# A three-stage decoder layer on one core: cross attention maxima per pair of heads, transfers of halves in two parts, a new step order

## The chip, the cores and the metric

The kernel runs on one core of one Trainium2 chip. The core has five engines that run side by side and meet only at semaphores: TensorE (matmuls, called PE in the profile, its weight loads PEld), VectorE (DVE), ScalarE (ACT), GpSimd (POOL) and SyncE (SP), which here only issues transfers. The metric is the device time of one execution in microseconds (us), the median of several runs.

## What is computed

Three blocks, each followed by a residual sum and a layer norm: gated self attention over `x`, cross attention from `x` to `ctx_1024`, and a mixture of experts with a capacity. There are 32 batch items of S = 100 tokens of width D = 256; the context has M = 361 keys. The cross attention, around which the change lies, is

```python
qh = (q @ Wq.T + bq).reshape(B, QN, H, DH).transpose(0, 2, 1, 3)
kh = (k @ Wk.T + bk).reshape(B, KN, H, DH).transpose(0, 2, 1, 3)
...
qh = layernorm(qh, q_gamma, q_beta) * scale
kh = layernorm(kh, k_gamma, k_beta)
attn = jax.nn.softmax(jnp.einsum('bhqd,bhkd->bhqk', qh, kh), axis=-1)
x = jnp.einsum('bhqk,bhkd->bhqd', attn, vh)
```

with H = 16 heads of DH = 16. The softmax needs the maximum of 361 scores for each of 16 heads and 100 queries.

## The kernel before

The batch items go through a software pipeline. Iteration `n` of the main part works on six items at once, one per stage: A (self attention's projections, maxima, scores; item n+2), B (gate, residual, cross queries; n+1), K (cross keys; n+1), X (cross maxima; n), V (cross values; n), Y (cross scores and output; n-1), T (residual, router, place among the experts; n-2). `iterations` unrolls the first and last iterations and runs the middle in a loop of two iterations per pass. Behind the pipeline come eight experts, which the change leaves alone.

Each engine has a `body` that lists its steps of one iteration in an order written out by hand. An engine takes its steps strictly in that order: a step that waits holds up all steps behind it on its engine. TensorE works on PSUM in three places. `MI`, two banks, is shared by all small steps: `MISC` lists them in TensorE's order, they take the two banks in turn, and `enter` waits until the step two places earlier has left. `ST`, four banks, takes scores in the order of `SCORES`. `MX`, two banks, takes the maxima in the order of `MAXIMA`: `X0` to `X15`, one head each (`cross_maximum`, L964 to L976), and two rounds for the self attention's maxima (`self_maxima`), each of which fills both banks. A single head's maximum takes bank `n % 2`: TensorE may write it when the maximum two places earlier is read (`back=2`), so that it fills one bank while VectorE reads the other:

```python
back = 1 if MAXIMA[MAXIMA.index(f"X{n}") - 1][0] == "A" else 2
pe.wait_ge(max_read, in_order(MAXIMA, f"X{n}", it, back=back))
```

VectorE's `cross_max` reads one bank with one reduction over 361 columns. All sixteen maxima are then transposed (TensorE's `X1`), copied by ScalarE and transferred to a row of the stacked queries `Qst`, where the scores of the next iteration subtract them.

Queries and keys are split into a high and a low half of 16 bits: ScalarE makes the high half (`self_hi`, `high_q`, `high_k`), GpSimd or VectorE subtracts for the low one (`self_lo`, `query_low`, `key_low`). SP then writes the halves to DRAM (the bounce, waiting for the low half) and, once that has landed, reads them back in another layout as a stack of 96 rows. `stack_self`, `stack_keys` and `stack_queries` do both in one go, so SP stands still between the bounce and the stack. SP's order in an iteration is `load_x` (for the A of the next iteration), `load_n`, `stack_self`, `stack_keys`, `load_c`, `stack_queries`; `load_c` waits for the step V6 of the same iteration, `stack_keys` for `key_low` 1.

## Time and profile before

| | |
|---|---|
| median of 3 runs | 1565.06 us (1562.82 to 1567.44) |
| the profiled execution | 1558.71 us, span 1556.9 us |
| busy in the span | PE 1203.6 us (77%), DVE 831.7 (53%), ACT 669.1 (43%), POOL 335.0 (22%) |
| mean granted TensorE clock | 0.896 of full speed |
| bounce of the keys, load of the context | 361 KB each |
| the three transfers that stack the keys | 180.5 KB each |

The profile is of one execution, with times from the span's start. Busy shares are means over stages with different limits. What sets the time is read from the chain of waits, which goes back from the last instruction to what released each step, and from the timeline of one iteration. Instructions overlap by their drain: a start-to-start distance is less than a duration.

### The profile page before, as it was taken

To read this page: it belongs to the slowest core of one execution; us is meant where nothing else is said; L and a number is where in the kernel's file an instruction comes from. 1 tells how busy PE (TensorE), PEld (TensorE's weight loads), DVE (VectorE), ACT (ScalarE), POOL (GpSimd) and SP (SyncE) were. 2 spreads that over 40 slices of the span, in tenths; PEclk is the share of its full clock that TensorE was granted. 3 is DMA by queue.
4 is the path that set the end of the run, shared out by engine and by line. 5 is a ranking of instruction groups with operands and counts; after the bars stand their busy time and mean duration, and the time that the engine had idled before them with its cause. 6 is when DMAs were issued, how large, how long until landed. Compare 5 with 4: busy or idle time off the path is not lost.

```text
span 1556.9 us, 33968 instructions
## 1 busy us (share of the span) xinstructions
PE 1203.6 (77%) x11098; PEld 873.9 (56%) x11098; DVE 831.7 (53%) x2482; ACT 669.1 (43%) x1611; POOL 335.0 (22%) x485
## 2 busy tenths in 40 slices
PE   3577877877888888888878888888878887775886
PEld 2354555555555555555555656565555555554774
DVE  4235555555655565555556555555555555543432
ACT  0124544445545444444445544444455454532110
POOL 2111221222222222222222222222222222210111
PEclk8668999999999999999999999999999999876998
DMA  4233333333333333333333333333333333206542
GB/s 157 47 80 83 83 73 86 86 75 84 81 71 78 75 83 76 84 84 84 84 84 84 80 73 82 72 84 84 78 77 81 71 78 74 66 18 214 194 148 72
DMA packets 187012, 134.99 MB, mean 87 GB/s; under 512 B 95798, under 2 KB 182762, under 8 KB 186734
## 3 DMA queue, kind: packets, MB, share of 16 engines
q1 hardware_dynamic: 181778, 127.50, 33.5%
q0 software_dynamic: 3200, 6.61, 1.4%
q8 instruction: 29, 0.48, 0.1%
q10 hardware_dynamic: 1984, 0.23, 0.1%
q14 instruction: 21, 0.17, 0.0%
HBM read 91.06 MB, written 43.00 MB: 86 GB/s over the span
## 4 chain that ended last, share of the span: by engine, by line
PE 38%; DMA 28%; SPq 9%; issue 9%; DVE 7%; POOL 4%; ACT 4%; DVEq 0%; POOLq 0%; ACTq 0%
DMA query_halves<-Qhl 8%; DMA self_stack<-self_halves 8%; DMA self_halves<-QKhl 6%; DMA Qst<-query_halves 5%; PE MI L1006 4%; POOL QKhl L701 4%; PE MI L809 4%; SPq L574 4%; PE MX L1123 4%; PE MI L810 3%; PE MX L837 3%; PE ST L993 3%; SPq L590 3%; PE MX L843 2%; PE ST L870 2%
## 5 line engine op out<-in xcount | busy, mean ns | idle before, releaser
L1427 DVE TENSOR_REDUCE negmax_x<-MX 100x1 bf16<-100x361 f32 x512 | 260.0, 532 | 123.8 <-PE MX L975 119.1
L1192 ACT ACTIVATE wide<-ST 128x800 f32<-128x800 f32 (+1 forms) x256 | 171.0, 669 | 222.7 <-PE ST L993 221.9
L975 PE MATMUL MX<-stacked,Qst 96*128 96x361 f16 x512 | 152.1, 327 | 40.3 <-DMA Qst<-query_halves 29.9
L707 POOL TENSOR_TENSOR Qhl<-Qx,Qhl 128x400 f16<-128x400 f32 x32 | 30.2, 944 | 695.0 <-ACT Qhl L1264 695.0
L837 PE MATMUL MX<-mask_q,identb 100*128 100x400 bf16 (+1 forms) x128 | 57.1, 547 | 93.8 <-DMA self_stack<-self_halves 92.4
L993 PE MATMUL ST<-Qst,stacked 112*128 112x200 f16 x768 | 124.5, 278 | 0.3 <-ACT wide L1192 0.3
L975 PEld LDWEIGHTS MX<-stacked,Qst 96*128 96x128 f16 x512 | 50.7, 102 | 101.8 <-issue 54.7
L701 POOL TENSOR_TENSOR QKhl<-QK,QKhl 128x900 f16<-128x900 f32 x32 | 60.5, 1891 | 204.9 <-ACT QKhl L1199 204.9
L1154 ACT ACTIVATE early<-MI,bkC 128x361 f32<-128x361 f32 x64 | 36.0, 562 | 148.8 <-PE MI L810 145.5
L993 PEld LDWEIGHTS ST<-Qst,stacked 112*128 112x128 f16 x768 | 72.5, 109 | 41.2 <-issue 26.2
L1398 DVE TENSOR_SCALAR QK<-MI,small,parity_s 128x100 f32<-128x100 f32 x128 | 42.6, 374 | 76.9 <-PE MI L810 72.9
L809 PE MATMUL MI<-cT,WkC 128*128 128x361 f32 x128 | 57.4, 531 | 31.2 <-DVE res L1518 27.8
L1419 DVE TENSOR_REDUCE negmax_s<-MX 100x4 bf16<-100x200 f32 x32 | 11.7, 366 | 122.6 <-PE MX L849 122.6
L1006 PE MATMUL MI<-wide,Vx 128*32 128x100 f32 (+1 forms) x3072 | 74.4, 252 | 0.0
L1420 DVE TENSOR_REDUCE negmax_s<-MX 100x8 bf16<-100x800 f32 x64 | 63.0, 985 | 15.4 <-PE MX L843 15.3
L1006 PEld LDWEIGHTS MI<-wide,Vx 128*32 128x32 f32 (+1 forms) x3072 | 67.3, 111 | 5.1 <-issue 4.8
L837 PEld LDWEIGHTS MX<-mask_q,identb 100*128 100x128 bf16 x128 | 13.3, 126 | 99.9 <-DMA self_stack<-self_halves 59.3
L809 PE MATMUL MI<-xT,weights 128*128 128x100 f32 (+1 forms) x320 | 67.4, 294 | 0.9 <-DVE bpv L1383 0.9
L1182 ACT ACTIVATE Ps<-ST 100x800 f32<-100x800 f32 x64 | 54.2, 847 | 27.1 <-PE ST L875 25.8
L810 PE MATMUL MI<-xT,weights 128*128 128x100 f32 (+1 forms) x320 | 63.3, 281 | 0.0
L809 PE MATMUL MI<-weights,cT 128*128 128x256 f32 (+1 forms) x192 | 60.9, 399 | 0.7 <-DVE logits L1539 0.7
L1226 ACT ACTIVATE Vx<-MI 128x256 f32<-128x256 f32 (+1 forms) x96 | 33.4, 382 | 63.5 <-PE MI L810 61.8
(259 smaller groups left out, 2918.4 us busy)
## 6 DMA issues: line engine op xcount, KB each, us to landing
stacked<-key_halves SPq DMA_DIRECT2D x96, 180.5 KB, 4.1
self_halves<-QKhl SPq DMA_DIRECT2D x32, 450.0 KB, 2.9
cT<-in_cT SPq DMA_DIRECT2D x32, 361.0 KB, 4.0
key_halves<-Khl SPq DMA_DIRECT2D x32, 361.0 KB, 2.7
self_stack<-self_halves SPq DMA_DIRECT2D x64, 150.0 KB, 3.9
Qst<-query_halves SPq DMA_DIRECT2D x96, 100.0 KB, 2.6
early<-in_w SPq DMA_DIRECT2D x8, 1024.0 KB
self_stack<-self_halves SPq DMA_DIRECT2D x32, 225.0 KB, 3.8
```

The lines of the kernel that those rows point to most:

```text
L574: sp.dma_start(for_rows, groups(self_halves, which, 3)[:, :, :, part_of]).then_inc(a_stack, 16)
L701: pool.tensor_tensor(QKhl[:, LOW], QK[:].rearrange("p t n -> p (t n)"), QKhl[:, HIGH], ALU.subtract).then_inc(a_lo, 1)
L809: pe.matmul(out, lhs(0), rhs(0), start=True, stop=False)
L810: return pe.matmul(out, lhs(1), rhs(1), start=False, stop=True)
L837: pe.matmul(MX[:, i, 0:n], identb[0:S], mask_q[:, 0:n], start=True, stop=True)
L975: pe.matmul(MX[:, n % 2, 0:M], Qst[p][0:96, n * S:n * S + 128], Kst[p][0:96, n // 2 * M:(n // 2 + 1) * M], start=True, stop=True).then_inc ...
L993: mm = pe.matmul(ST[:, first + i, c:c + 2 * S], Kst[p][:, k:k + 128], Qst[p][:, 2 * pair * S:2 * (pair + 1) * S], start=True, stop=True)
L1006: mm = pe.matmul(ps[VW * j:VW * (j + 1), g * S:(g + 1) * S], Vx[p][0:n, kt, 4 * g + j], Px[0:n, c:c + S], start=(kt == 0), stop=(kt == 2))
L1123: mm = pe.matmul(MX[0:S, s, 0:D], hT[:, m, s * S:(s + 1) * S], W2[p][:, m], start=(m == 0), stop=(m == 7))
L1192: act.activation(cross_part(Px, u), ST[0:n, first:first + 2, 0:width], ACT.Exp).then_inc(st_exp, 1)
L1420: dve.tensor_reduce(out[:, 2 * g:2 * g + 2], MX[0:S, :, 0:400].rearrange("p i (u k) -> p i u k", k=S), X, ALU.max, negate=True).then_inc(m ...
L1427: dve.tensor_reduce(negmax_x[:, n:n + 1], MX[0:S, n % 2, 0:M], X, ALU.max, negate=True).then_inc(max_read, 1)
```

## The change

One step `cross_maximum(n)` now writes two heads into the two banks of `MX`, and one reduction reads both; there are eight of them, `X0` to `X7`, and each waits until the unit before it is read (`back=1`). The three transfers of halves are divided: `bounce_self`, `bounce_keys` and `bounce_queries` wait for the low half and write to DRAM, `stack_self`, `stack_keys` and `stack_queries` wait for the landing and read back. SP's order becomes `bounce_self`, `stack_self`, `bounce_keys`, `load_c`, `load_x`, `load_n`, `bounce_queries`, `stack_keys`, `stack_queries`. The orders of TensorE, ScalarE, VectorE and GpSimd and the lists `MISC` and `MAXIMA` are rearranged. No arithmetic changes. In the four last orders of the diff only the new lines are shown, the removed ones are those of the kernel above.

```diff
@@ -57,11 +57,10 @@
 OFFSET = {"T": -2, "Y": -1, "X": 0, "V": 0, "K": 1, "A": 2, "B": 1}
-MISC = ["B1", "A1", "A2", "K1", "T2", "T3", "B2", "K2", "K3", "T4", "B3", "K4", "T5", "B4", "A4", "V5", "B5",
-        "T6", "B6", "X1", "B7", "Y1", "A6", "V6", "A7", "Y2"]
-
-MAXIMA = ["X0", "X1", "X2", "X3", "X4", "X5", "X6", "X7", "X8", "X9", "X10", "X11", "X12", "As0", "As1",
-          "X13", "X14", "X15"]
+MISC = ["A1", "A2", "T2", "B1", "K1", "T3", "B2", "K2", "K3", "K4", "T4", "B3", "B4", "T5", "A4", "V5", "B5",
+        "B6", "T6", "B7", "Y1", "V6", "A6", "X1", "Y2", "A7"]
+
+MAXIMA = ["X0", "X1", "X2", "X3", "X4", "X5", "As0", "As1", "X6", "X7"]
 SCORES = ["Y0", "Y1", "Y2", "Y3", "Y4", "Y5", "Y6", "Y7", "As0", "As1", "As2"]
...
@@ -554,7 +553,7 @@
                 return halves[which].rearrange("(a x) (t n) -> x t a n", a=4, t=tiles)
-            def stack_self(it):
+            def bounce_self(it):
                 a = it.of("A")
                 made, read = held(sp, a.done()), held(sp, a.done(per=80, back=1))
@@ -562,6 +561,10 @@
                 sp.wait_ge(a_lo, made)
                 sp.wait_ge(a_stack, read)
                 sp.dma_start(self_halves.rearrange("h p n -> p h n"), QKhl[:]).then_inc(a_out, 16)
+
+            def stack_self(it):
+
+                a = it.of("A")
                 out, free = held(sp, a.done(per=16)), held(sp, in_order(SCORES, "As2", it.before()) if it.n > FIRST else 0)
                 sp.wait_ge(started, 1)
                 sp.wait_ge(a_out, out)
@@ -573,13 +576,16 @@
                         for_rows = rows[32 * row:32 * row + 32, :, :, part_of]
                         sp.dma_start(for_rows, groups(self_halves, which, 3)[:, :, :, part_of]).then_inc(a_stack, 16)
-            def stack(it, b, target, source, halves, order, made, count_made, out, stacked):
+            def bounce(b, source, halves, made, count_made, out, stacked):
                 ready, read = held(sp, b.done(per=count_made)), held(sp, Seq(b.n - 1, b.j).pairs(48))
                 sp.wait_ge(started, 1)
                 sp.wait_ge(made, ready)
                 sp.wait_ge(stacked[1 - b.parity], read)
                 sp.dma_start(halves.rearrange("h p n -> p h n"), source[:]).then_inc(out, 16)
+
+            def stack(it, b, target, source, halves, order, out, stacked):
+
                 there, free = held(sp, b.done(per=16)), held(sp, in_order(SCORES, "Y7", it) if it.has("Y") else 0)
                 sp.wait_ge(started, 1)
                 sp.wait_ge(out, there)
@@ -589,27 +595,38 @@
                 for row, which in enumerate(order):
                     sp.dma_start(rows[32 * row:32 * row + 32], groups(halves, which, 2)).then_inc(stacked[b.parity], 16)
+            def bounce_keys(it):
+                bounce(it.of("K"), Khl, key_halves, k_lo, 2, k_out, k_stack)
+
             def stack_keys(it):
                 b = it.of("K")
-                stack(it, b, Kst[b.parity], Khl, key_halves, K_ROWS, k_lo, 2, k_out, k_stack)
+                stack(it, b, Kst[b.parity], Khl, key_halves, K_ROWS, k_out, k_stack)
+
+            def bounce_queries(it):
+                bounce(it.of("B"), Qhl, query_halves, b_ql, 1, b_out, b_stack)
             def stack_queries(it):
                 b = it.of("B")
-                stack(it, b, Qst[b.parity], Qhl, query_halves, Q_ROWS, b_ql, 1, b_out, b_stack)
+                stack(it, b, Qst[b.parity], Qhl, query_halves, Q_ROWS, b_out, b_stack)
             load_x(Seq(0))
             def body(it):
+                if it.has("A"):
+                    bounce_self(it)
+                    stack_self(it)
+                if it.has("K"):
+                    bounce_keys(it)
+                if it.n + 2 < B:
+                    load_c(Seq(it.n + 2, it.j))
                 if it.n + 3 < B:
                     load_x(Seq(it.n + 3, it.j))
                 if it.n + 2 < B:
                     load_n(Seq(it.n + 2, it.j))
-                if it.has("A"):
-                    stack_self(it)
+                if it.has("B"):
+                    bounce_queries(it)
                 if it.has("K"):
                     stack_keys(it)
-                if it.n + 2 < B:
-                    load_c(Seq(it.n + 2, it.j))
                 if it.has("B"):
                     stack_queries(it)
...
@@ -743,13 +760,10 @@
             def body(it):
                 A, Bs, T = it.of("A"), it.of("B"), it.of("T")
                 a, k, b, x, y, t = (it.has(stage) for stage in "AKBXYT")
-                if a: pair_sums(A)
-                if b: gate_local(Bs, it)
-                if a: self_lo(it)
-                if b: gate_remote(Bs, it); mix(Bs); query_low(it)
-                if t: keep_x2(T)
-                if b: x1_bias(Bs)
-                if t: scatter(T)
+                if a: pair_sums(A); self_lo(it)
+                if b: gate_local(Bs, it); gate_remote(Bs, it); mix(Bs); x1_bias(Bs)
+                if t: keep_x2(T); scatter(T)
+                if b: query_low(it)
             iterations(pool, body)
...
@@ -967,17 +981,19 @@
                 b = it.of("X")
                 p = b.parity
-                back = 1 if MAXIMA[MAXIMA.index(f"X{n}") - 1][0] == "A" else 2
-                pe.wait_ge(max_read, in_order(MAXIMA, f"X{n}", it, back=back))
+                pe.wait_ge(max_read, in_order(MAXIMA, f"X{n}", it, back=1))
                 if n == 0:
                     pe.wait_ge(k_stack[p], b.pairs(48))
                     pe.wait_ge(b_stack[p], b.pairs(48))
-                pe.matmul(MX[:, n % 2, 0:M], Qst[p][0:96, n * S:n * S + 128], Kst[p][0:96, n // 2 * M:(n // 2 + 1) * M],
-                          start=True, stop=True).then_inc(max_full, 1)
+                for i in range(2):
+                    h = 2 * n + i
+                    mm = pe.matmul(MX[:, i, 0:M], Qst[p][0:96, h * S:h * S + 128], Kst[p][0:96, n * M:(n + 1) * M],
+                                   start=True, stop=True)
+                mm.then_inc(max_full, 1)
             def X1(it):
                 ps = enter("X1", it)
-                pe.wait_ge(max_read, in_order(MAXIMA, "X15", it))
+                pe.wait_ge(max_read, in_order(MAXIMA, "X7", it))
                 pe.transpose(ps[:, 0:S // 2].bitcast(BF16), negmax_x[:], identb[0:S, 0:S]).then_inc(filled["X1"], 1)
             def cross_scores(it, u):
...
@@ -1044,55 +1060,50 @@
             def body(it):
                 a, k, b, x, y, t, v = (it.has(stage) for stage in "AKBXYTV")
+                if a: A1(it); A2(it)
+                if y: cross_scores(it, 0); cross_scores(it, 1)
+                if t: T2(it)
                 if b: B1(it)
+                if y: cross_scores(it, 2)
+                if x: cross_maximum(it, 0)
                 if k: K12(it, 0)
                 if x: cross_maximum(it, 1)
+                if t: T3(it)
                 if x: cross_maximum(it, 2)
+                if b: B2(it)
+                if k: K12(it, 1)
+                if x: cross_maximum(it, 3)
+                if y: cross_scores(it, 3)
+                if x: cross_maximum(it, 4)
+                if k: K34(it, 0); K34(it, 1)
                 if x: cross_maximum(it, 5)
                 if y: cross_scores(it, 4)
                 if t: T4(it)
                 if b: B3(it)
+                if a: self_maxima(it, 0)
+                if b: B4(it)
+                if y: cross_scores(it, 5)
+                if a: self_maxima(it, 1)
+                if y: cross_scores(it, 6)
                 if t: T5(it)
+                if a: A4(it)
+                if x: cross_maximum(it, 6)
                 if v: V56(it, [0, 1])
+                if y: cross_scores(it, 7)
                 if b: B5(it)
                 if a: self_scores(it, 0)
+                if b: B6(it)
+                if x: cross_maximum(it, 7)
+                if a: self_scores(it, 1)
                 if t: T6(it)
+                if a: self_scores(it, 2)
+                if b: B7(it)
+                if y: Y1(it)
+                if v: V56(it, [2])
+                if a: A6(it)
                 if x: X1(it)
+                if y: Y2(it)
                 if a: A7(it)
             iterations(pe, body)
...
@@ -1274,38 +1285,38 @@
             def body(it):
                 a, k, b, x, y, t, v = (it.has(stage) for stage in "AKBXYTV")
+                if y: cross_exp(it, 0); cross_exp(it, 1)
+                if t: copy_out("T2", it, OxT[:], halves)
+                if a: self_hi(it)
                 if b: copy_out("B1", it, latT[:], lambda ps: ps[0:64, 0:S])
+                if y: cross_exp(it, 2)
                 if k: K12(it, 0)
                 if t: rstd(it.of("T"), rs2, ln2, mv2, t_ln, t_rs)
+                if k: K12(it, 1)
+                if y: cross_exp(it, 3)
                 if b: gate_exp(it)
+                if k: K34(it, 0); K34(it, 1)
+                if t: copy_out("T4", it, x2T[:], halves)
+                if b: copy_out("B3", it, mixT[:], halves)
                 if y: cross_exp(it, 4)
                 if k: high_k(it, 0)
                 if y: cross_exp(it, 5); cross_exp(it, 6)
+                if a: A4(it)
+                if t: router_exp(it)
                 if b: rstd(it.of("B"), rs1, ln1, mv1, b_ln, b_rs)
+                if k: high_k(it, 1)
                 if v: values(it, [0, 1])
                 if b: copy_out("B5", it, x1T[:], halves)
                 if y: cross_exp(it, 7)
                 if a: self_exp(it, 0)
                 if b: B6(it)
                 if a: self_exp(it, 1); self_exp(it, 2)
                 if b: B7(it)
                 if y: copy_out("Y1", it, OxU[:], lambda ps: ps[:, 0:4 * S], (filled["Y2"], it.of("Y").done(back=1)))
                 if b: high_q(it)
+                if v: values(it, [2])
                 if a: copy_out("A6", it, OsT[:], lambda ps: ps[:, 0:5 * S], (filled["A7"], it.of("A").done(back=1)))
+                if x: X1(it)
             iterations(act, body)
...
@@ -1424,7 +1435,7 @@
                 dve.wait_ge(max_full, in_order(MAXIMA, f"X{n}", it))
                 if n == 0:
                     dve.wait_ge(filled["X1"], it.of("X").done(back=1))
-                dve.tensor_reduce(negmax_x[:, n:n + 1], MX[0:S, n % 2, 0:M], X, ALU.max, negate=True).then_inc(max_read, 1)
+                dve.tensor_reduce(negmax_x[:, 2 * n:2 * n + 2], MX[0:S, :, 0:M], X, ALU.max, negate=True).then_inc(max_read, 1)
             def A7(it):
                 b = it.of("A")
...
@@ -1575,33 +1586,31 @@
             def body(it):
                 a, k, b, x, y, t = (it.has(stage) for stage in "AKBXYT")
                 if a: A1(it); A2(it)
+                if x: cross_max(it, 0); cross_max(it, 1)
+                if t: T3(it)
+                if x: cross_max(it, 2)
+                if b: B2(it)
+                if x: cross_max(it, 3)
+                if b: gate_sum(it)
+                if x: cross_max(it, 4)
+                if b: gating(it)
+                if t: norm2(it)
+                if k: key_norm(it, 0)
                 if x: cross_max(it, 5)
                 if a: self_max(it, 0)
                 if b: B4(it)
+                if k: key_norm(it, 1)
                 if a: self_max(it, 1)
                 if t: route_to(it)
+                if x: cross_max(it, 6)
                 if b: norm1(it)
+                if k: key_low(it, 0)
+                if x: cross_max(it, 7)
                 if t: place_in(it)
                 if b: queries(it)
+                if k: key_low(it, 1)
+                if y: Y2(it)
                 if a: A7(it)
             iterations(dve, body)
```

## Rows read from the trace of the kernel before

**Rows 1.** Windows of two loop iterations: length, busy us (count) of five engines, clock, DMA.
```profile
379.70:420.60 40.90, 33.65 (x367) 24.21 (x368) 23.87 (x71) 20.62 (x49) 9.72 (x14) 0.96 0.35 85
...
747.87:788.76 40.89, 33.18 (x331) 23.74 (x330) 24.04 (x71) 20.03 (x49) 9.74 (x14) 0.92 0.36 81
```

**Rows 2.** Chain that ended last: start us, us, what; the stacked queries' landing, in four iterations.
```profile
147.04 2.50 DMA Qst<-query_halves
...
390.44 2.65 DMA Qst<-query_halves
...
430.28 2.58 DMA Qst<-query_halves
...
1331.94 2.56 DMA Qst<-query_halves
```

**Rows 3.** Timeline of TensorE in one iteration: start, us, instruction, [idle before, releaser].
```profile
755.04 0.46 PE L809 MATMUL MI<-xT,weights 128*128 128x100 f32 x2
...
760.94 0.31 PE L975 MATMUL MX<-stacked,Qst 96*128 96x361 f16 x1 [0.59 <-DMA Qst<-query_halves]
...
774.75 1.01 PE L837 MATMUL MX<-mask_q,identb 100*128 100x500 bf16 x2 [2.39 <-DMA self_stack<-self_halves]
...
781.62 0.21 PE L856 MATMUL MI<-identb,negmax_s 100*128 100x100 bf16 x1 [1.23 <-DVE logits L1539]
...
786.14 0.39 PE L810 MATMUL MI<-x1T,WqC 128*128 128x100 f32 x2
```

**Rows 4.** Windows of TensorE alone: length, busy us (count), granted clock, DMA share, GB/s.
```profile
774.00:775.00 1.00, 0.25 (x1) 0.50 0.00 0
...
780.00:781.00 1.00, 0.39 (x8) 1.00 0.00 0
```

**Rows 5.** Timeline of VectorE in the same iteration.
```profile
750.52 0.38 DVE L1488 TENSOR_SCALAR Qx<-qn,gq,bq2n 128x200 f32<-128x200 f32 x1
...
759.95 0.25 DVE L1411 TENSOR_SCALAR QK<-MI,small 64x50 f32<-64x50 f32 x1
...
764.30 0.54 DVE L1427 TENSOR_REDUCE negmax_x<-MX 100x1 bf16<-100x361 f32 x1 [0.56 <-PE MX L975]
...
776.92 0.98 DVE L1420 TENSOR_REDUCE negmax_s<-MX 100x8 bf16<-100x800 f32 x1
...
786.14 0.58 DVE L1502 SCALAR_TENSOR_TENSOR Khl<-early,small,Khl 128x361 f16<-128x361 f32 x1
```

**Rows 6.** Windows of VectorE alone, from the first maximum to the thirteenth's read.
```profile
761.29:773.35 12.06, 10.33 (x24) 0.99 0.45 100
```

**Rows 7.** Timeline of ScalarE (and its queue) in the same iteration.
```profile
755.19 0.84 ACT L1192 ACTIVATE wide<-ST 128x800 f32<-128x800 f32 x1 [0.23 <-PE ST L993]
...
762.03 0.50 ACT L1192 ACTIVATE wide<-ST 105x400 f32<-105x400 f32 x1
...
762.41 0.95 ACT L1199 ACTIVATE QKhl<-QK 128x900 f16<-128x900 f32 x1
...
783.91 0.66 ACT L1226 ACTIVATE Vx<-MI 128x256 f32<-128x256 f32 x2 [1.80 <-PE MI L810]
...
788.02 0.55 ACTq L1218 DMA_DIRECT2D Qst<-turned_x  x1
```

**Rows 8.** Chain of waits in the same iteration: the last self stack transfer.
```profile
771.04 3.67 DMA self_stack<-self_halves
```

**Rows 9.** Timeline of SP's queue in the same iteration: when a transfer is issued.
```profile
753.03 0.53 SPq L582 DMA_DIRECT2D query_halves<-Qhl  x1
...
759.09 0.61 SPq L543 DMA_DIRECT2D xT<-in_xT  x1
...
786.79 0.36 SPq L582 DMA_DIRECT2D key_halves<-Khl  x1
```

**Rows 10.** Issues of xT's load, KB, us to landing: 41 to 46, then 747 to 790.
```profile
xT<-in_xT SPq DMA_DIRECT2D x1, 100.0 KB, 3.7
...
xT<-in_xT SPq DMA_DIRECT2D x1, 100.0 KB, 2.4
```

More of the change, by code:

```diff
@@ L1065, in body @@
-                if k: K34(it, 0)
+                if b: B2(it)
[4 more added lines that the diff above has]
+                if k: K34(it, 0); K34(it, 1)
+                if x: cross_maximum(it, 5)
                 if y: cross_scores(it, 4)
                 if t: T4(it)
-                if x: cross_maximum(it, 9)
                 if b: B3(it)
-                if x: cross_maximum(it, 10)
@@ L1071, in body @@
-                if k: K34(it, 1)
-                if x: cross_maximum(it, 11); cross_maximum(it, 12)
-                if t: T5(it)
-                if a: self_maxima(it, 0)
-                if y: cross_scores(it, 5)
-                if b: B4(it)
-                if y: cross_scores(it, 6)
-                if a: self_maxima(it, 1); A4(it)
-                if x: cross_maximum(it, 13); cross_maximum(it, 14)
+                if a: self_maxima(it, 0)
+                if b: B4(it)
+                if y: cross_scores(it, 5)
@@ L1080, in body @@
+                if a: self_maxima(it, 1)
+                if y: cross_scores(it, 6)
+                if t: T5(it)
+                if a: A4(it)
+                if x: cross_maximum(it, 6)
                 if v: V56(it, [0, 1])
+                if y: cross_scores(it, 7)
                 if b: B5(it)
-                if y: cross_scores(it, 7)
                 if a: self_scores(it, 0)
+                if b: B6(it)
+                if x: cross_maximum(it, 7)
+                if a: self_scores(it, 1)
@@ L1084, in body @@
                 if t: T6(it)
-                if x: cross_maximum(it, 15)
-                if b: B6(it)
-                if x: X1(it)
-                if a: self_scores(it, 1)
-                if b: B7(it)
-                if a: self_scores(it, 2)
-                if y: Y1(it)
-                if a: A6(it)
-                if v: V56(it, [2])
+                if a: self_scores(it, 2)
[3 more added lines that the diff above has]
+                if a: A6(it)
@@ L1094, in body @@
+                if x: X1(it)
+                if y: Y2(it)
                 if a: A7(it)
-                if y: Y2(it)
             iterations(pe, body)
@@ L1297, in body @@
                 if y: cross_exp(it, 7)
-                if k: high_k(it, 1)
                 if a: self_exp(it, 0)
                 if b: B6(it)
-                if t: router_exp(it)
-                if x: X1(it)
                 if a: self_exp(it, 1); self_exp(it, 2)
@@ L1306, in body @@
                 if b: high_q(it)
+                if v: values(it, [2])
                 if a: copy_out("A6", it, OsT[:], lambda ps: ps[:, 0:5 * S], (filled["A7"], it.of("A").done(back=1)))
-                if v: values(it, [2])
+                if x: X1(it)
             iterations(act, body)
@@ L1577, in body @@
                 if a: A1(it); A2(it)
-                if x: cross_max(it, 0); cross_max(it, 1); cross_max(it, 2); cross_max(it, 3); cross_max(it, 4)
-                if x: cross_max(it, 5)
-                if b: B2(it)
-                if x: cross_max(it, 6)
-                if t: T3(it)
-                if b: gate_sum(it)
-                if t: norm2(it)
-                if x: cross_max(it, 7)
-                if b: gating(it)
-                if x: cross_max(it, 8); cross_max(it, 9)
-                if k: key_norm(it, 0)
-                if x: cross_max(it, 10)
-                if k: key_low(it, 0)
-                if x: cross_max(it, 11); cross_max(it, 12)
+                if x: cross_max(it, 0); cross_max(it, 1)
[8 more added lines that the diff above has]
+                if k: key_norm(it, 0)
+                if x: cross_max(it, 5)
                 if a: self_max(it, 0)
                 if b: B4(it)
+                if k: key_norm(it, 1)
                 if a: self_max(it, 1)
                 if t: route_to(it)
-                if x: cross_max(it, 13)
-                if k: key_norm(it, 1)
+                if x: cross_max(it, 6)
                 if b: norm1(it)
-                if x: cross_max(it, 14); cross_max(it, 15)
-                if k: key_low(it, 1)
+                if k: key_low(it, 0)
+                if x: cross_max(it, 7)
                 if t: place_in(it)
                 if b: queries(it)
+                if k: key_low(it, 1)
+                if y: Y2(it)
                 if a: A7(it)
-                if y: Y2(it)
             iterations(dve, body)
```

23 lines of the change are left out of this document (removed).

## The prediction

> **What bounds the kernel now.** I read the windows first, then the chain of waits, then one iteration's timeline engine by engine. In a loop iteration TensorE is busy 33.2 of 40.9 us and VectorE 24.0 [rows 1]. So no engine is full; the order of the steps and the waits between engines set the time. The chain shows what repeats: the landing of the stacked queries starts 30 times, from 147.04 to 1331.94, which makes 29 steady periods of (1331.94 - 147.04) / 29 = 40.86 us [rows 2]. They cover 1185 of the span's 1556.9 us. The profiled execution took 1558.7 us, 6.3 under the median of 1565.06, so I take differences in the profile and apply them to the median.
>
> I cut one period at three points where TensorE passes something that everyone waits for [rows 3]: the self projection A1 starts at 755.04, the first self maxima start at 774.75 (2.39 us of idle before it, until the self stack lands), and B6 (queries projected) ends at 786.14 + 0.39 = 786.53. The next A1 starts at 755.04 + 40.86 = 795.9. The three parts are **19.7, 11.8 and 9.4 us**. Prices below are from the same iteration.
>
> The granted clock belongs to the second part: it is 0.50 at 774 to 775 and back at 1.00 at 780 to 781 [rows 4], that is 1.2 GHz instead of 2.4 for some 6.5 us (a mean of 0.92 over 40.9 us is 0.08 x 40.9 / 0.5 = 6.5) that begin in the idle before the first self maxima. What that costs shows in two iterations: at a mean clock of 0.96 instead of 0.92 [rows 1] the period was 430.28 - 390.44 = 39.84 us [rows 2], so half a low stretch is worth 1.0 us and a whole one about 2.1.
>
> **The maxima.** A reduction of 361 columns takes 0.54 us, one of 800 columns over both banks 0.98 [rows 5]. Between them 722 columns lie at 0.54 + 361 x (0.44 / 439) = 0.90 us. Sixteen of 0.54 become eight of 0.90: 8.6 to 7.2 us of VectorE, 1.4 us per iteration. It is not the bound, so this alone is worth between nothing and 1.4 us; I take nothing. The price is the buffering: MX is now written and read as one pair, TensorE may write pair n+1 only after pair n is read. From write to read a round costs 0.31 + 0.17 us for the two matmuls (the start of the second and the end of it; one alone took 0.31 [rows 3]), 0.90 for the reduction and about 0.1 for two semaphores: 1.5 us, eight times, in which TensorE needs other work and stalls behind its own wait if there is none. From the first maximum to the read of the old thirteenth VectorE had 10.33 us of work in 12.06 [rows 6]; less thirteen single reductions (6.4, an estimate of 0.49 each where they follow one another) and one key_low (0.58) that leaves 3.4, plus six pairs 5.4, plus the reloads that no other VectorE step covers, about three of 0.6: 10.6 us from the first pair's write to the sixth pair's read. The first pair is written 6.4 us after A1 (A1, A2, two score steps, then B1, whose bank VectorE leaves when A2 is out at 760.20, 5.2 after A1 [rows 5]; then 0.2 + 0.35 + 0.5). So the sixth pair is read **17.0 us after A1**, and the self maxima, next in line for MX, can't start before.
>
> **The self chain.** ScalarE's high half of QK starts at 762.41, 7.4 us after A1, though VectorE had QK ready at 760.20 [rows 5, 7]: keys, a copy and scores stand before it. In the new order only two score exponentials (0.84 and 0.50 [rows 7]) and the T2 copy (0.35, an estimate: under the 0.50 of the wider one) stand before it; scores 0 are done at A1 + 4.2, so it starts at 4.3 + 0.75 + 0.45 + 0.35, **5.85 us after A1**, 1.5 earlier. GpSimd takes self_lo second and SP has bounce_self first, so neither delays it. From there to the self maxima the chain is as before, 774.75 - 762.41 = 12.34 us: subtraction, bounce, five stack issues, 3.67 from the last issue to landing [rows 8]. First part: 5.85 + 12.34 = **18.2 us** instead of 19.7. The stack, not the maxima at 17.0, ends last. Behind the wait stand B4, A4 and all of the tail.
>
> **From the self maxima to B6.** B4 follows at once (a score step of 0.3 is moved behind it), so B4's statistics on VectorE come 0.3 earlier; key_norm 1 (0.6, like key_low 1 [rows 5]) is put before the second self maxima and hides in the wait for their write; A4 no longer waits for the router's logits (0.1). From the self maxima to A4 it was 781.62 - 774.75 = 6.87 us [rows 3]; I take 6.5. From A4 to B6's end it was 4.91. The router's exponential, rstd and high_k 1 now lie on ScalarE in it, an estimated 1.4 us (five short operations, each under the 0.50 of the odd exponential), where ScalarE idled 1.80 before it took V5 [rows 7]; between 4.6 and 5.4, I keep 4.9. Second part: **11.4 us** with the low clock. Without it the maxima and B4 go in half the time, worth at most the 2.1 above; VectorE then holds A4 up, so I estimate 1.4 of it: 10.0. The idle before the self maxima shrinks from 2.39 to about 1.6 us (B3, the step ahead, is out at an estimated 16.6 after A1), but the steps ahead of it are now spaced by the maxima's round trips, so TensorE is less busy there than before. I take it that the clock still falls once per iteration.
>
> **From B6 to the next A1.** VectorE's queries end at 750.52 + 0.38 = 750.90, 5.26 after B6 (745.64); router exponential and the X1 copy with its DMA issue of 0.55 [rows 7] leave ScalarE's line ahead of them, which brings 1.05: 4.2. TensorE's tail behind them (Y1, V6, A6, X1, Y2, A7) is the same work; it would let the next A1 start at about 8.5, the old 9.4 less most of that 1.05. But SP's order now puts bounce_keys, which waits for key_low 1 behind the queries (0.58 [rows 5]), **ahead of load_c and load_x**. Key_low 1 ends at 4.8, the bounce is issued until 5.25 (0.36), load_c until 6.1 (0.6, as long as load_x's own), load_x at 6.35 [rows 9]. In the kernel before load_x went a whole iteration ahead. Alone xT needs 2.4 us to land; once, in the start, right behind a cT load, it needed 3.7 [rows 10]. Bounds 8.75 and 10.05; the new place is behind a bounce and a cT load, 722 KB, like the second row, so I take **10.05 us** instead of 9.4. The Trainium skill (DMA: Bandwidth & Descriptors, section Queues, rings and completion order) says that each DMA engine consumes descriptors in ring order, which speaks for the upper end; the trace agrees with 3.7 against 2.4.
>
> Load_c, load_n and bounce_queries come after; the query bounce is issued at 7.7 instead of 7.4 (753.03 [rows 9]), stack_keys now goes between it and the queries' stack, and the stacked queries land at about 15.9, 5.85 after A1, just when the first pair of maxima asks (5.85). That cover is thin: a landing 1 us later moves the sixth pair's read from 17.0 to 18.0 and still costs nothing, 2 us costs 0.8.
>
> **Sum.** 18.2 + 11.4 + 10.05 = 39.65 us instead of 40.86, -1.2 per period, 29 periods: -35 us. At both ends fewer steps lie beside the rounds of maxima and the last queries queue behind the last keys; between -3 and +6, I take +1. Profiled: 1558.7 - 34 = 1525; median: 1565 - 34 = **1531 us**.
>
> **Rivals.** (1) *The clock falls a second time.* The wait for xT leaves TensorE idle for 1.5 us before A1, and A1 to K1 is dense. A second low stretch costs 2.1 us by the price above, and up to 3.0 in a part bound by TensorE. It decides from 1.2 us per period on: 41.75 to 42.65, +26 to +52, 1591 to 1617 us; if it happens in two of three iterations, 1575. For it: the rounds make many small idles in the head. Against it: the idle of 1.23 us before A4 leaves the clock at 1.00 [rows 3, 4]. The Trainium skill (TensorE: Matmul & The Clock Gate, section A second HAM failure mode: psum-queue depth-cycling) describes this: small idles between groups of matmuls make the clock oscillate. By it the time is this rival's. (2) *More is won.* If xT lands at its lone 2.4 us, A1 comes at 8.8, the maxima wait for the queries' landing and the period is about 38.4: -71, 1494 us. If the clock doesn't fall, the second part is 10.0: 38.25, -76, 1490. Both: about 1450. For it: the iteration that had half a low stretch [rows 1]. (3) *It doesn't do what it says*: the stacked queries land 2.5 us late because 541 KB of keys go ahead of them; the sixth pair's read replaces the self stack as the last wait and the period stays at 40.4 to 41: 1552 to 1570 us.
>
> **How the numbers follow.** Forecast 0.44, rival 1 0.23, rival 2 0.22, rival 3 0.11. Forecast alone is 1510 to 1552 us (clock half a stretch less; 0.5 us more on each of two parts). For 8 in 10 I cut the outer part of rivals 1 and 2: 1485 to 1592. Measurements of this kernel tell about 0.3% from no change, 1560.4 to 1569.8 us. Of rival 3 0.02 is faster, 0.08 within and 0.01 slower. Faster: 0.44 + 0.22 + 0.02 = 0.68; same: 0.08; slower: 0.23 + 0.01 = 0.24.
>
> **What would show it.** Right: the chain of waits has a period near 39.7 and holds xT's load before A1; QK's high half starts 5.9 us after A1; the self maxima start at 18.2 behind the stack's landing; the pair reduction takes 0.90 us. Wrong: A1 waits for no load (rival 2), a clock of 0.5 also around A1 or in the maxima (rival 1), the first pair waits for the queries by over 1.5 us (rival 3). A pair reduction well above 0.98 us would break the sum at its base.

## The result and the profile after

The changed kernel took **1580.34 us** (median of 4 runs, 1578.93 to 1582.84), the kernel before 1563.94 beside it on the same chip (4 runs, 1555.73 to 1567.44). The ratio is 1.0115, with a 95% interval of 1.0085 to 1.0145: slower, where the prediction said 1531 us and faster. The profiled execution has a span of 1578.5 us, 21.6 more than before.

First the chain of waits of the changed kernel (start us, us, what), where [rows 8] stood before. It now holds three transfers per iteration: xT's load, where the queries' bounce and stack stood, then the bounce of the self halves and the self stack:

```profile
760.39 4.32 DMA xT<-in_xT
...
801.15 4.17 DMA xT<-in_xT
...
805.37 0.47 PE MI L823 x2
...
812.75 0.97 ACT QKhl L1210
...
815.83 2.82 DMA self_halves<-QKhl
...
821.33 3.62 DMA self_stack<-self_halves
...
825.00 0.59 PE MX L851 x2
```

The timeline of TensorE in that iteration answers [rows 3]. The rows are A1's first pair of matmuls, a later one of A1, the first pair of maxima, the self maxima, A4 and B6.

```profile
805.37 0.47 PE L823 MATMUL MI<-xT,weights 128*128 128x100 f32 x2 [1.79 <-DMA xT<-in_xT]
...
806.72 0.63 PE L823 MATMUL MI<-xT,weights 128*128 128x100 f32 x2
...
812.79 0.47 PE L990 MATMUL MX<-stacked,Qst 96*128 96x361 f16 x2
...
825.00 0.59 PE L851 MATMUL MX<-mask_q,identb 100*128 100x500 bf16 x2 [1.16 <-DMA self_stack<-self_halves]
...
830.30 0.22 PE L870 MATMUL MI<-identb,negmax_s 100*128 100x100 bf16 x1 [0.18 <-DVE negmax_s L1431]
...
834.16 0.43 PE L823 MATMUL MI<-x1T,WqC 128*128 128x100 f32 x2
```

A1 starts 40.6 us after the A1 before it (764.76), as far apart as before the change. Windows of TensorE alone (length, busy, granted clock, DMA share, GB/s) answer [rows 4]:

```profile
804.00:805.00 1.00, 0.00 (x0) 1.00 1.00 317
...
806.00:807.00 1.00, 1.00 (x7) 0.50 1.13 211
...
809.00:810.00 1.00, 1.00 (x6) 0.84 1.06 161
810.00:811.00 1.00, 1.00 (x15) 1.00 0.01 2
...
827.00:828.00 1.00, 1.00 (x6) 0.50 0.00 0
...
830.00:831.00 1.00, 0.82 (x7) 1.00 0.00 0
```

The clock falls **twice** per iteration. Behind the 1.79 us in which TensorE waits for xT, the densest matmuls of the iteration (A1, A2) run at 0.50, 1.2 GHz; behind the wait for the self stack it falls again, for a shorter time than before. SP's queue shows why xT is late, against [rows 9]:

```profile
799.47 0.37 SPq L585 DMA_DIRECT2D key_halves<-Khl  x1
800.30 0.62 SPq L534 DMA_DIRECT2D cT<-in_cT  x1
801.15 0.60 SPq L542 DMA_DIRECT2D xT<-in_xT  x1
```

And the waits of TensorE over the whole span (us in total, times, longest), the first and second, then the group of the pair reduction (busy, mean ns):

```profile
PE MI L823 <- DMA xT<-in_xT: 58.9, 30, 5.3
PE MX L851 <- DMA self_stack<-self_halves: 57.4, 32, 14.3
```

```profile
L1438 DVE TENSOR_REDUCE negmax_x<-MX 100x2 bf16<-100x722 f32 x256 | 232.0, 906 | 168.5 <-PE MX L990 168.1
```

To compare kernels I cut every iteration as in the prediction, but at B6's *start* (its end is 1.1 us later), and take means over items 5 to 28 of one profiled execution, from the starts on TensorE's timeline; the clock is the mean of windows of the same parts.

| profiled kernel | A1 to self maxima | to B6 | to next A1 | period | clock in 6 us from A1 | clock, self maxima to B6 |
|---|---|---|---|---|---|---|
| before | 19.96 | 10.67 | 10.33 | 40.97 | 1.00 | 0.77 |
| after | 19.96 | 9.40 | 11.69 | 41.05 | 0.69 | 0.85 |
| load_x first | 18.22 | 9.31 | 9.86 | 37.38 | 1.00 | 0.91 |
| wait filled | 18.03 | 9.89 | 11.71 | 39.63 | 1.00 | 0.81 |
| late load alone | 21.89 | 10.32 | 12.20 | 44.41 | 0.51 | 0.79 |
| pairs alone | 19.85 | 10.72 | 10.45 | 41.02 | 1.00 | 0.81 |
| load_x ahead of load_c | 18.74 | 9.04 | 10.02 | 37.81 | 1.00 | 0.95 |
| single heads, load_x first | 18.73 | 9.41 | 9.86 | 37.99 | 1.00 | 0.84 |
| the same, second profile | 19.27 | 9.55 | 9.86 | 38.68 | 1.00 | 0.85 |
| load_x first, second profile | 18.80 | 9.18 | 9.86 | 37.84 | 1.00 | 0.92 |

The period hardly moved (+0.08); a gain of 1.27 us in the second part is paid back by 1.36 in the third. The 21.6 us of the span are: the start (to the A1 of item 5) 230.15 - 222.13 = 8.0, items 5 to 29 1.9, items 29 to 31 2.2, the end (from the last A1) 278.96 - 269.54 = 9.4. The starts and ends are of one profile each; two profiles of one kernel below differ there by 1.2 to 2.1 us.

### The profile page after: what moved, and what is told of

Its sections match the earlier page's. It is cut to its first block, busy times and chain, and to the rows that moved or that the text cites. A ratio compares the mean times of both kernels' runs of the same rounds, so it can differ in the third digit from the quotient of the medians.

```text
span 1578.5 us, 33402 instructions
## 1 busy us (share of the span) xinstructions
PE 1220.2 (77%) x11098; PEld 905.5 (57%) x11098; DVE 806.8 (51%) x2226; ACT 665.2 (42%) x1611; POOL 359.9 (23%) x485
## 4 chain that ended last, share of the span: by engine, by line
PE 39%; DMA 21%; issue 15%; DVE 7%; SPq 6%; POOL 5%; ACT 5%; ACTq 1%; POOLq 0%; DVEq 0%
PE MI L823 9%; PE MI L824 8%; DMA self_stack<-self_halves 7%; DMA xT<-in_xT 7%; DMA self_halves<-QKhl 6%; PE MI L1022 4%; POOL QKhl L718 4%; PE MX L1134 4%; SPq L577 3%; DVE negmax_s L1431 2%; PE ST L823 2%; PE ST L884 2%; PE ST L889 2%; ACT QKhl L1210 1%; PE ST L824 1%
## 5 line engine op out<-in xcount | busy, mean ns | idle before, releaser
L1438 DVE TENSOR_REDUCE negmax_x<-MX 100x2 bf16<-100x722 f32 x256 | 232.0, 906 | 168.5 <-PE MX L990 168.1
L990 PE MATMUL MX<-stacked,Qst 96*128 96x361 f16 x512 | 126.0, 328 | 42.9 <-DVE negmax_x L1438 32.0
L823 PE MATMUL MI<-xT,weights 128*128 128x100 f32 (+1 forms) x320 | 86.7, 365 | 59.8 <-DMA xT<-in_xT 58.9
L1009 PE MATMUL ST<-Qst,stacked 112*128 112x200 f16 x768 | 112.8, 267 | 8.7 <-DMA Qst<-turned_x 5.1
L823 PEld LDWEIGHTS MI<-xT,weights 128*128 128x128 f32 (+1 forms) x320 | 64.4, 252 | 82.5 <-DMA xT<-in_xT 47.5
L733 POOL TENSOR_TENSOR x_all<-x,bpv 100x256 f32 (+1 forms) x32 | 29.7, 928 | 323.1 <-DVE x L1489 323.1
L990 PEld LDWEIGHTS MX<-stacked,Qst 96*128 96x128 f16 x512 | 40.4, 101 | 100.8 <-DVE negmax_x L1438 83.0
L851 PE MATMUL MX<-mask_q,identb 100*128 100x400 bf16 (+1 forms) x128 | 44.2, 435 | 62.3 <-DMA self_stack<-self_halves 57.4
L824 PE MATMUL MI<-xT,weights 128*128 128x100 f32 (+1 forms) x320 | 83.9, 357 | 0.0
L823 PE MATMUL MI<-weights,cT 128*128 128x256 f32 (+1 forms) x192 | 69.5, 448 | 0.0
L824 PEld LDWEIGHTS MI<-xT,weights 128*128 128x128 f32 (+1 forms) x320 | 68.6, 263 | 0.0
L824 PE MATMUL MI<-weights,cT 128*128 128x256 f32 (+1 forms) x192 | 65.5, 427 | 0.0
L1520 DVE RECIPROCAL recip_x<-MI 100x16 f32<-100x16 f32 x32 | 8.2, 257 | 107.6 <-PE MI L1030 107.6
```

Of the source, the lines that this page charges most:

```text
L823: pe.matmul(out, lhs(0), rhs(0), start=True, stop=False)
L824: return pe.matmul(out, lhs(1), rhs(1), start=False, stop=True)
L990: mm = pe.matmul(MX[:, i, 0:M], Qst[p][0:96, h * S:h * S + 128], Kst[p][0:96, n * M:(n + 1) * M], start=True, stop=True)
L1009: mm = pe.matmul(ST[:, first + i, c:c + 2 * S], Kst[p][:, k:k + 128], Qst[p][:, 2 * pair * S:2 * (pair + 1) * S], start=True, stop=True)
L1438: dve.tensor_reduce(negmax_x[:, 2 * n:2 * n + 2], MX[0:S, :, 0:M], X, ALU.max, negate=True).then_inc(max_read, 1)
```

## The experiments

**Load_x first.** The changed kernel, with load_x and load_n back at the head of SP's order. All else of the change stays.

```diff
             def body(it):
+                if it.n + 3 < B:
+                    load_x(Seq(it.n + 3, it.j))
+                if it.n + 2 < B:
+                    load_n(Seq(it.n + 2, it.j))
                 if it.has("A"):
                     bounce_self(it)
...
-                if it.n + 3 < B:
-                    load_x(Seq(it.n + 3, it.j))
-                if it.n + 2 < B:
-                    load_n(Seq(it.n + 2, it.j))
```

> The changed kernel with load_x and load_n at the head of SP's iteration again, as in the kernel before; all else as changed. Theory (the load of xT behind bounce_keys and load_c makes TensorE idle before A1, and the clock then falls in A1 and A2): A1 starts 1 us or more earlier after B6, A1 and A2 run at clock 1.00, the period falls from 41.05 to 38 to 39 us and the time from 1580 to 1490 to 1520. Rival (the rounds of pair maxima make the clock fall, wherever it falls): A1 comes earlier but the low stretch only moves, period 40 to 41, 1550 to 1580.

Measured: 1471.72 us (1464.45 to 1473.99), ratio to before 0.940 (0.936 to 0.944). Its timeline of TensorE shows A1 without a wait and at full speed, 0.39 us where the changed kernel has 0.63:

```profile
818.58 0.46 PE L823 MATMUL MI<-xT,weights 128*128 128x100 f32 x2
...
819.55 0.39 PE L823 MATMUL MI<-xT,weights 128*128 128x100 f32 x2
```

So load_x's place in SP's order is worth 109 us and hid a gain of 6%, more than the theory's 1490 to 1520. The start is back too: the A1 of item 5 is at 221.9.

What the self maxima wait for is no longer the same. Two of TensorE's waits in this kernel (us in total, times, longest), for GpSimd's mix in B3, the step just ahead of the self maxima, and for the self stack:

```profile
PE MI L933 <- POOL mixed L729: 24.9, 31, 2.3
PE MX L851 <- DMA self_stack<-self_halves: 19.5, 7, 14.0
```

The self stack lands 17.9 us after A1 (mean over items 5 to 28), but TensorE's own line, B3 last, comes to the self maxima at 18.2, so only 7 of 32 rounds wait for the stack.

**Wait filled.** The changed kernel, with eight matmuls ahead of A1's wait; they write into MX, which is free there, and nobody reads what they make. xT stays late, but TensorE isn't idle.

```diff
+                for i in range(8):
+                    pe.matmul(MX[:, i % 2, 0:500], identb[0:S], mask_q[:, 0:500], start=True, stop=True)
```

> The changed kernel with eight matmuls of 500 columns (about 0.21 us each, their result is not used) put in front of A1's wait for xT, so that TensorE is busy in the wait of 1.8 us that it has there; nothing comes earlier. Theory (the idle before A1 lets the clock fall in A1 and A2): clock 1.00 in the 6 us from A1 on instead of 0.69, the stretch from A1 to the self maxima falls from 19.96 to 18.4, 1530 to 1550 us. Rival (the clock falls for what lies ahead of the wait, the small matmuls of the tail or the maxima): clock and time as changed, 1575 to 1590.

Measured: 1537.82 us (1534.84 to 1540.82), ratio 0.983 (0.980 to 0.987). Timeline of TensorE, then a window of the same kernel:

```profile
861.83 1.86 PE L830 MATMUL MX<-mask_q,identb 100*128 100x500 bf16 x8
863.95 0.47 PE L823 MATMUL MI<-xT,weights 128*128 128x100 f32 x2 [0.27 <-DMA xT<-in_xT]
...
864.92 0.39 PE L823 MATMUL MI<-xT,weights 128*128 128x100 f32 x2
```

```profile
865.00:866.00 1.00, 1.00 (x10) 1.00 1.19 163
```

A1 starts as late as in the changed kernel (11.71 us after B6 against 11.69), with the DMA engines as busy (1.19 against 1.13), but at full clock. The first part falls from 19.96 to 18.03, of which the second part gives 0.49 back. The self maxima wait for the self stack, as they did in the changed kernel:

```profile
PE MX L853 <- DMA self_stack<-self_halves: 49.7, 31, 13.9
```

So the low clock around A1 came from the idle, not from the transfers beside it, and is worth 1.42 us of period (41.05 - 39.63); the lateness itself is worth the other 2.25 (39.63 - 37.38), or 1.79 by the second profile with load_x first.

**Late load alone.** The kernel before, with load_x and load_n moved behind load_c.

```diff
-                if it.n + 3 < B:
-                    load_x(Seq(it.n + 3, it.j))
-                if it.n + 2 < B:
-                    load_n(Seq(it.n + 2, it.j))
                 if it.has("A"):
                     stack_self(it)
...
                     load_c(Seq(it.n + 2, it.j))
+                if it.n + 3 < B:
+                    load_x(Seq(it.n + 3, it.j))
+                if it.n + 2 < B:
+                    load_n(Seq(it.n + 2, it.j))
```

> The kernel before with load_x and load_n moved behind load_c, nothing else changed. Theory: A1 waits for xT there too, and the period grows from 40.97 by 1.5 to 3 us: 1605 to 1650. If the place of the load is harmless in the old order, 1560 to 1575.

Measured: 1660.53 us (1656.47 to 1661.81), ratio 1.0615 (1.0578 to 1.0651). The same mechanism in the old order, and dearer than the theory had it: 3.44 us per period. Timeline and window of this kernel:

```profile
810.84 0.75 PE L809 MATMUL MI<-xT,weights 128*128 128x100 f32 x2 [1.57 <-DMA xT<-in_xT]
```

```profile
812.00:813.00 1.00, 1.00 (x7) 0.50 0.03 10
```

Here the clock is low in a stretch with almost no DMA traffic (share 0.03). That alone doesn't tell idle from traffic, since it fell in the wait, beside a share of 0.81 (810 to 811); the wait filled does. And load_x pays here for one more thing ahead of it, load_c's wait for V6. SP's waits there (us in total, times, longest), 1.2 us a time:

```profile
SPq L534 <- PE MI L810: 35.8, 29, 1.6
```

**Pairs alone.** The kernel before, with the pair written and read at the odd head's place; SP's order and all others stay.

```diff
+                if n % 2 == 0:
+                    return
+                n //= 2
+                pe.wait_ge(max_read, in_order(MAXIMA, f"X{n}", it, back=1))
...
-                dve.tensor_reduce(negmax_x[:, n:n + 1], MX[0:S, n % 2, 0:M], X, ALU.max, negate=True).then_inc(max_read, 1)
+                dve.tensor_reduce(negmax_x[:, 2 * n:2 * n + 2], MX[0:S, :, 0:M], X, ALU.max, negate=True).then_inc(max_read, 1)
```

> The kernel before with the pairs of maxima alone: one round for two heads at the place of the odd head, eight reductions of 722 columns, no other order and no divided transfers. Theory (pairs cost little by themselves): within 0.7 per cent of the kernel before, 1553 to 1575. Rival (the loss of the second buffer is what costs): 0.5 us per period or more, above 1578.

Measured: 1570.11 us (10 runs, 1561.97 to 1576.26), ratio 1.0049 (1.0025 to 1.0072). VectorE saves its 28 us, and the period stays (41.02): in the old order the maxima aren't what A1 to self maxima waits for (30 of the 32 rounds wait for the self stack). Of the 9.2 us that its profiled span is longer, 7.4 lie ahead of the A1 of item 5, at 229.6; what holds it up there was not looked into.

**Load_x ahead of load_c.** The changed kernel, with load_x and load_n one place earlier, still behind the bounce of the keys.

```diff
                     bounce_keys(it)
-                if it.n + 2 < B:
-                    load_c(Seq(it.n + 2, it.j))
                 if it.n + 3 < B:
                     load_x(Seq(it.n + 3, it.j))
                 if it.n + 2 < B:
                     load_n(Seq(it.n + 2, it.j))
+                if it.n + 2 < B:
+                    load_c(Seq(it.n + 2, it.j))
```

> The changed kernel with load_x and load_n moved one place: behind the bounce of the keys, but ahead of load_c. Theory (xT is late because 361 KB of the context are issued ahead of it on the same queue): issued at 800.3 instead of 801.15 in the iteration shown and landing in 2.4 to 3.2 us instead of 4.2, xT is there at 802.7 to 803.5, before A1's turn at 803.6; A1 waits for nothing and the clock stays; the period is 37.4 to 38.3 us. The start keeps its 8 us, since load_x still stands behind the bounce of the keys and its wait: 1480 to 1510 us in all. Rival (the bounce of the keys ahead of it is enough): landing 4 us after the issue, A1 waits 0.7 to 0.9 us, half the clock's loss stays; period 39.3 to 40.2 us, 1530 to 1560 us.

Measured: 1494.28 us (1485.69 to 1500.85), ratio 0.958 (0.954 to 0.962). SP's queue and the chain of this kernel:

```profile
784.72 0.37 SPq L585 DMA_DIRECT2D key_halves<-Khl  x1
785.42 0.63 SPq L542 DMA_DIRECT2D xT<-in_xT  x1
786.54 0.34 SPq L550 DMA_DIRECT2D xn<-in_x  x1
787.21 0.60 SPq L534 DMA_DIRECT2D cT<-in_cT  x1
```

```profile
785.42 3.56 DMA xT<-in_xT
789.03 0.47 PE MI L823 x2
```

The theory's total came, by a part of the rival's way: the bounce alone still keeps xT's landing at 3.6 us, more than the theory's 2.4 to 3.2. But the load is issued 0.70 us after the bounce instead of 1.68, and lands 4.3 us after it instead of 5.9 (805.32 - 799.47). A1's wait falls to a mean of 0.18 us, and the clock holds. So load_c ahead of load_x is what made the change slow: its issue, its 361 KB, and its wait for V6, a step of TensorE's tail. That wait is the smallest of the three; in the changed kernel SP has it 27 times, 0.2 us each:

```profile
SPq L533 <- PE MI L824: 5.8, 27, 0.3
```

The expectation was wrong on the start: the A1 of item 5 is at 223.7, not 8 us late, so 6.5 of the start's 8.0 us went with load_c's place in these two profiles. That is a weak reading: pairs alone, with every load in its old place, has 229.6.

**Single heads, load_x first.** The kernel of the first experiment, with the sixteen single-head maxima in two banks in turn, in the changed order.

```diff
-MAXIMA = ["X0", "X1", "X2", "X3", "X4", "X5", "As0", "As1", "X6", "X7"]
+MAXIMA = [f"X{n}" for n in range(12)] + ["As0", "As1", "X12", "X13", "X14", "X15"]
...
+                for h in (2 * n, 2 * n + 1):
+                    dve.wait_ge(max_full, in_order(MAXIMA, f"X{h}", it))
+                    dve.tensor_reduce(negmax_x[:, h:h + 1], MX[0:S, h % 2, 0:M], X, ALU.max, negate=True).then_inc(max_read, 1)
```

> The kernel with load_x at the head of SP's order (1471.7 us), with the sixteen single-head maxima of the kernel before, in two banks in turn, in the changed order of steps. Theory (the pairs are worth what the prediction's sum holds: 16 reductions of 0.54 against 8 of 0.90 us, and DVE sets the stretch from A1 to the self maxima): that stretch grows from 18.2 to 19 to 19.7 us, the period by 0.8 to 1.5 us: 1493 to 1516 us. Rival (the pairs are worth nothing, as in the old order, where they cost 0.05 us per period): period 37.2 to 37.5 us, 1462 to 1473 us. For the end: if the pairs hold up the rounds at the end, where TensorE has nothing else to do while VectorE reads both banks, the time from the last A1 to the end falls from 277.0 to 269 to 271 us; if it is the order of steps, it stays at 275 to 278 us.

Measured: 1482.94 us (1475.92 to 1483.78), ratio 0.948 (0.944 to 0.952), between the theory and the rival, with a period of 37.99. Since it ran on another chip than its comparison, both ran again side by side.

> The kernel with load_x at the head of SP's order, once more, beside the one with single-head maxima on the same chip, since the two were measured on different chips (1471.7 and 1482.9 us, ratios 0.940 and 0.948 to the kernel before). Theory (the pairs are worth some 0.6 us per period in the new order, as the two profiles have it: 37.38 and 37.99): this one is 8 to 18 us under the other. Rival (the difference was the chips'): under 5 us.

> The same with single-head maxima. Theory: period 37.8 to 38.1 us, 8 to 18 us above the kernel with pairs. Rival: within 5 us of it. In both cases the time from the last A1 to the end is 274 to 276 us here and 276 to 278 with the pairs, if the pairs cost some 2 us at the end and the order of steps the other 5.

Measured: pairs 1473.07 us (1471.48 to 1486.35), ratio 0.939 (0.937 to 0.942); single heads 1490.85 (1485.11 to 1500.74), ratio 0.951 (0.947 to 0.954). The intervals are apart: in the new order the pairs are worth 17.8 us, 1.2% (the theory had 8 to 18), where in the old one they cost half a per cent. The group of the single reduction (busy, mean ns), beside 232.0 us and 906 ns for the pairs:

```profile
L1438 DVE TENSOR_REDUCE negmax_x<-MX 100x1 bf16<-100x361 f32 x512 | 249.0, 529 | 195.8 <-PE MX L990 194.6
```

From the last A1 to the end it is 277.0 and 278.5 us with pairs, 274.7 and 276.2 with single heads, in two profiles each: the pairs cost 2.3 us at the end. At the start the A1 of item 5 comes at 221.9 and 224.0 with pairs, 219.1 and 217.9 without. Most of the gain lies between A1 and the self maxima, where TensorE's line ends last: the self stack lands as early in both (17.9 and 18.2 us after A1 with pairs, 17.9 and 18.1 with single heads), but TensorE comes to the self maxima at 18.2 and 18.8 with pairs and at 18.7 and 19.3 with single heads. Which of its steps make the half microsecond was not followed up.

**Query bounce ahead of load_c.** The kernel of the first experiment, with bounce_queries moved ahead of load_c, for X0's wait for the stacked queries.

```diff
                     bounce_keys(it)
-                if it.n + 2 < B:
-                    load_c(Seq(it.n + 2, it.j))
                 if it.has("B"):
                     bounce_queries(it)
+                if it.n + 2 < B:
+                    load_c(Seq(it.n + 2, it.j))
```

> The kernel with load_x at the head of SP's order, with the bounce of the queries moved ahead of load_c as well. There X0 waits 1.0 us per iteration for the stacked queries. Theory (the queries are held by the 361 KB of the context ahead of their bounce): their bounce lands 0.5 to 1 us earlier, and X0's wait falls by as much; period 36.5 to 37.1 us, 1445 to 1463 us. Rival (the bounce waits for the low half, which is made last, so that nothing comes earlier, and the context comes later for the next keys): period 37.3 to 37.9 us, 1468 to 1490 us.

Measured: 1474.22 us (1472.19 to 1478.65), ratio 0.944 (0.940 to 0.947), period 37.40: the rival. TensorE's waits of this kernel, in which the queries' landing has not become less (40.6 in the first experiment):

```profile
PE MX L990 <- DMA Qst<-query_halves: 44.9, 32, 5.0
```

What would bring the queries earlier was not tried further.

## Why the prediction was wrong

**The step that failed** is "I take it that the clock still falls once per iteration", and with it rival 1's chance of 0.23. Its mechanism is what happened, at the place it named: TensorE idles for xT (1.6 to 2.3 us in all 25 iterations of items 5 to 29; rival 1 had 1.5), then A1 and A2 run at half clock for most of their length, which costs 1.42 us per period (after against wait filled). I had held against it that 1.23 us of idle before A4 left the clock at 1.00. That row was of a shorter idle ahead of other work; it did not bear on this place, and nothing in the trace of before showed an idle ahead of A1. What I gave in its favour, the small idles that the rounds make, is not the cause: load_x first has the same rounds, and A1 runs at 1.00. The Trainium skill (TensorE: Matmul & The Clock Gate, section HAM oscillation — how this bites in real kernels) tells of a kernel that waits for a load in every step and starts every step cold; the row at 806 to 807 with 0.50 agrees with it, though the waits it tells of are longer than the 1.6 to 2.3 us here; it is closer than the section that I cited for the rival.

The terms of the sum, one by one:

- **A1 to self maxima**, 18.2 us predicted: 19.96 measured. The working was right but for the clock, as the wait filled shows step by step (means over items 5 to 28): QK's high half starts 5.67 us after A1 (5.85 predicted), the first pair at 5.81 (5.85), the sixth pair is read at 16.71 (17.0), the stack lands at 17.92, and the self maxima start at 18.03. The 18.22 with load_x first is near 18.2 by luck: there the first pair waits for the queries until 6.96, the sixth is read at 17.98, and TensorE's line ends last, not the stack. In the changed kernel, at half clock, QK's high half starts 7.38 us after A1 (812.75 - 805.37), and the self stack comes later with it.
- **Self maxima to B6**: 0.4 us less predicted, 1.27 less measured. This size was wrong in the change's favour. The clock there rose from 0.77 to 0.85 instead of staying as before, so rival 2 had a part of the truth as well.
- **B6 to the next A1**: 0.65 us more predicted, 1.36 more measured. The iteration shown has 10.54 us from B6's end (794.83) against my 10.05. Load_x's issue came where I put it, 6.32 us after B6's end against 6.35, though by two errors that cancel: the bounce was issued 0.25 us earlier than I had it, and load_c then waited for V6, for which I had no term. The term that was mis-sized is the landing: 4.2 us (median of 24 loads), where I took 3.7 from [rows 10], the slowest row that I had.
- **Pairs**: the reduction takes 0.906 us, 0.90 predicted. "I take nothing" for the gain was too little: 17.8 us of the possible 29 x 1.4 = 41 show once A1 waits for nothing, and none in the old order; in the changed kernel as it stands their worth was not measured.
- **The ends**: +1 us predicted, start +8.0 and end +9.4 measured. I had not priced xT's lateness in the first iterations, which by the kernel with load_x ahead of load_c is 6.5 of the 8.0, in one profile each. Of the end some 2.3 are the pairs. The rest of it belongs to something else in the change: with load_x first and single heads the end is still 5 to 7 us longer than before (274.7 and 276.2 against 269.5). Which of the moved steps that is was not tried.

Put together with the price that the runs give, the forecast of the period was close: with A1's clock kept, it is 39.63 us (wait filled) against 39.65 predicted. In part that is luck. Cut at B6's end as in the prediction, the three parts are 18.0, 11.0 and 10.6 us against 18.2, 11.4 and 10.05, so 0.55 too little in the third hides 0.6 too much in the first two. The miss of sign is one low stretch, 1.42 us per period, and the ends.

Rival 1's price for that stretch, 2.1 to 3.0 us, was too high. I had taken it from one period of 39.84 us and the mean clock of a window that only overlaps it [rows 1] and is itself 40.90 us long. From A1 to A1, over items 5 to 28, three periods of the kernel before have a mean clock of 0.96 (windows of TensorE alone):

```profile
263.56:304.09 40.53, 32.23 (x331) 0.96 0.34 83
346.27:387.26 40.99, 32.34 (x332) 0.96 0.35 82
387.26:427.12 39.86, 32.52 (x331) 0.96 0.36 84
```

Their mean is 40.46, 0.5 under the 40.97 of all. By them half a stretch is worth 0.5 us, an estimate, where I took 1.0. Even at its lower end the price was some 20 us too high over 29 periods; the ends, items 29 to 31 with them, were 18 us above my +1. So the 1580 us came near rival 1's 1591 by two errors that nearly cancel.

## What to carry to other kernels

On a queue that issues in order, a load that waits for nothing belongs ahead of every wait and of every large transfer of its iteration; price a move by all that then stands before it, bytes included. When a wait is added ahead of a dense group of matmuls, price the group at half clock as the main case, not as a rival. And a cheaper operation can only show where the last wait hangs on it: try it again after the larger stall is gone.

## What the runs showed of the hardware

**The landing of one load by what is issued ahead of it**: xT, 100 KB, took a median of 2.5 us with the load at the head of SP's order (before; 2.7 and 3.0 in two profiles with load_x first), 3.5 right behind the 361 KB bounce of the keys, and 4.2 behind that and the 361 KB of the context. These are medians over the loads from 200 to 1200 us. The Trainium skill (DMA: Bandwidth & Descriptors, section Queues, rings and completion order) says that a DMA engine takes its descriptors in ring order; the three medians agree.

**Idle alone does not tell whether the clock falls.** Over items 5 to 29 (first 4 us of A1): in the changed kernel 1.6 to 2.3 us of idle went with a clock of 0.50 to 0.72; with load_x ahead of load_c, idles up to 1.18 us with 1.00; in the late load alone, idles of 1.1 to 2.15 us, all 25 with 0.50. So about 1.1 us went with either, and what else decides is left open.

The fastest kernel of these runs is the change with load_x at the head of SP's order: 1471.72 and 1473.07 us, 6% under the kernel before.
